# Attention with quantised side product: who casts the probabilities, and who reads P times V out of PSUM

**Trace summary.** The page is one execution under the profiler, slowest core; times in us unless marked ns, Lnnn a source line. Parts: engine busy times, 40 slices in busy tenths (PEclk is TensorE's granted clock), DMA queues, the critical chain, the costliest instruction groups (busy, mean ns, idle before and its releaser), DMA issues.

```text
span 1272.0 us, 28532 instructions
## 1 busy us (share of the span) xinstructions
PE 1244.6 (98%) x10631; PEld 679.3 (53%) x10631; DVE 1006.6 (79%) x2288; ACT 747.7 (59%) x1295; POOL 833.5 (66%) x570
## 2 busy tenths in 40 slices
PE   8999999999999999999999999999999999999999
PEld 5444444444444446555655655655555565565544
DVE  7766788899995678888898888889888888988221
ACT  5553122132321178888878877877887787887610
POOL 2243333333342169899999999999999999999800
PEclk9999999999999999999999999999999999999999
DMA  8769736365732156686753333443583563432151
GB/s 321 188 136 212 208 111 204 101 188 168 215 116 88 57 80 76 93 132 83 120 170 105 99 101 109 131 135 112 147 179 110 150 160 100 110 95 71 51 174 50
DMA packets 198921, 167.16 MB, mean 131 GB/s; under 512 B 100736, under 2 KB 158592, under 8 KB 198784
## 3 DMA queue, kind: packets, MB, share of 16 engines
q1 hardware_dynamic: 182464, 149.60, 47.3%
q10 hardware_dynamic: 16320, 15.73, 3.9%
HBM read 95.68 MB, written 55.71 MB: 119 GB/s over the span
## 4 chain that ended last, share of the span: by engine, by line
PE 83%; DVE 6%; issue 4%; ACT 3%; SPq 2%; DMA 1%; POOL 0%; DVEq 0%; ACTq 0%
PE bank L236 9%; PE bank L237 9%; PE bank L238 9%; PE bank L1274 9%; PE bank L1276 9%; PE bank L1275 9%; PE bank L891 8%; PE bank L1657 8%; PE bank L1685 6%; DVE arena L911 3%; PE bank L1686 3%; DMA arena<-in_L_attn_wv 1%; PE bank L680 1%; PE bank L682 1%; PE bank L681 1%
## 5 line engine op out<-in xcount | busy, mean ns | idle before, releaser
L1432 POOL TENSOR_TENSOR arena<-arena 128x768 f16<-128x768 f32 x384 | 621.6, 1648 | 68.9 <-ACT arena L1517 48.9
L908 DVE CUSTOM_DVE_ANT_0 bank<-bank,arena 128x128 f32<-128x128 f32 (+3 forms) x512 | 242.1, 500 | 79.5 <-PE bank L891 78.9
L1510 ACT ACTIVATE arena<-bank 128x512 f32<-128x512 f32 x448 | 263.0, 588 | 52.3 <-PE bank L1657 51.3
L1517 ACT ACTIVATE arena<-arena 128x768 f16<-128x768 f32 (+1 forms) x320 | 248.4, 776 | 6.1
L236 PE MATMUL bank<-wslot,xnT_h 128*128 128x512 f16 x632 | 239.7, 379 | 1.4 <-DVE arena L1590 1.4
L238 PE MATMUL bank<-wslot,xnT_l 128*128 128x512 f16 x632 | 238.8, 378 | 0.0
L237 PE MATMUL bank<-wslot,xnT_h 128*128 128x512 f16 x632 | 238.5, 377 | 0.0
L891 PE MATMUL bank<-arena 96*128 96x512 f16 (+3 forms) x768 | 223.0, 326 | 15.5 <-DVE arena L911 12.2
L1657 PE MATMUL bank<-arena 98*128 98x128 f16 (+3 forms) x1152 | 219.4, 271 | 0.9 <-DMA arena<-arena 0.4
L1073 POOL TENSOR_TENSOR arena<-arena 128x512 f32<-128x512 f32 x32 | 50.5, 1579 | 227.5 <-DVE arena L1139 227.4
L1274 PE MATMUL bank<-xnT_h,arena 128*128 128x512 f16 x512 | 194.1, 379 | 0.0
(11 more groups left out here) (131 smaller groups left out, 1691.1 us busy)
## 6 DMA issues: line engine op xcount, KB each, us to landing
arena<-in_L_attn_x SPq DMA_DIRECT2D x34, 256.0 KB, 3.0
arena<-v_scr SPq DMA_DIRECT2D x64, 130.0 KB, 2.5
q_scr<-arena ACTq DMA_DIRECT2D x64, 128.0 KB
w_scr<-arena SPq DMA_DIRECT2D x32, 256.0 KB, 3.3
arena<-q_scr SPq DMA_DIRECT2D x64, 128.0 KB, 2.6
arena<-k_scr SPq DMA_DIRECT2D x64, 128.0 KB, 2.5
wslot<-w_scr SPq DMA_DIRECT2D x16, 512.0 KB, 4.3
y_scr<-arena SPq DMA_DIRECT2D x32, 256.0 KB, 2.1
```

The lines of the kernel that those rows point to most:

```text
L1432: nc.gpsimd.tensor_tensor(p_l[:, n % 2, cs], p32[:, cs], p_h[:, n % 2, cs], ALU.subtract).then_inc(s_lop, 1)
L1510: act.activation(p32[:, 512 * u:512 * u + 512], src, ACT.Exp, scale=scales[n % H // HG]).then_inc(s_exp, 1)
```

**Old kernel.**

- median of three runs: 1275.4 us
- the profiled execution, its time / its span: 1273.86 us / 1272.0 us
- TensorE busy: 1244.6 us (98%)
- VectorE busy: 1006.6 us (79%)
- ScalarE busy: 747.7 us (59%)
- GpSimd busy: 833.5 us (66%)
- from 480 to 1180 us: ScalarE's two longest waits, for VectorE's mask / for TensorE: 78.4 us / 48.0 us
- from 480 to 1180 us: GpSimd waits for ScalarE's cast / VectorE's cast: 40.4 us / 14.7 us
- first stage: TensorE waits for V's weight maxima (once): 1.3 us
- first stage: TensorE waits for VectorE's diagonal, query and key scale (once): 1.2 us
- granted TensorE clock over the span: 1.000

**Task.**

```python
xn = _layernorm(x)
q, k, v = xn @ wq, xn @ wk, xn @ wv          # 32 heads of 32, rotary on q and k
scores = where(causal, einsum('bqhd,bkhd->bhqk', q, k) / sqrt(32), min)
probs = softmax(scores)
out = einsum('bhqk,bkhd->bqhd', probs, v).reshape(b, s, d) @ wo
w = dequantize(W_q, scale, zero)             # two 4-bit numbers in each int32, groups of 64
return x + out + einsum('bsi,oi->bso', xn, w)
```

**Patch.** ScalarE casts the whole of p32 in six pieces of 768 columns a head, where it did four of 768 and one of 384 and VectorE the last 1152 columns. ScalarE's two copies a head of P times V's parts from PSUM to SBUF are gone: VectorE takes reciprocals and sums straight from PSUM, one bank at a time and in other places of its order. GpSimd makes the low half of a finished group of heads ahead of the normalising. In the first stage the two small products that turn and spread the weight maxima come some chunks later.

```diff
-ACT_HIGH = 27 * P
-HIGHS = 5
+HIGHS = 6
...
                 if c == 3:
                     transposes(0)
                     transposes(1)
+                if c == 4:
 
                     pe.wait_ge(s_wmax, 1)
                     max_to_rows(pe, WV, WV + 1, banks[7])
-                if c == 4:
+                if c == 6:
                     pe.wait_ge(s_id, 13)
                     diagonal_to_all(pe, 0, WV, WV + 1, banks[7])
...
-                        if (t, n, c) == (5, 1, 3):
+                        if (t, n, c) == (5, 1, 6):
                             diagonal_to_all(pe, 1, QK[0], QK[0] + 2, banks[0])
...
             def normalise(n):
                 g = n // 4
-                wait(pool, s_osum, n + 1)
+                for half in range(2):
+                    wait(pool, s_c[half], n + 1)
...
                 if n >= 1:
                     low(n - 1, 2)
-
-                if n == LAST:
-                    group_low(high_group(n - 1))
+                    if high_group(n - 1) is not None:
+                        group_low(high_group(n - 1))
                 if n >= 2:
                     normalise(n - 2)
                 low(n, 0)
                 low(n, 1)
-                if n < LAST and high_group(n - 1) is not None:
-                    group_low(high_group(n - 1))
...
-            def copy_pv(n, half):
-                wait(act, s_pv, QT * n + 4 * (half + 1))
-                wait(act, s_osum, n - 1)
-                act.activation(c32[:, n % 2, 4 * half:4 * half + 4, :].rearrange("p t c -> p (t c)"),
-                               turn[half][:, 0:4 * VW], ACT.Copy).then_inc(s_c[half], 1)
...
             def high(n, h):
-                at, end = h * (CW // 2), min((h + 1) * (CW // 2), ACT_HIGH)
+                at, end = h * (CW // 2), (h + 1) * (CW // 2)
...
                 exps(n, 0)
-                if n >= 2:
-                    copy_pv(n - 2, 1)
                 exps(n, 1)
                 high(n, 0)
...
                 exps(n, 7)
-                if n >= 1:
-                    copy_pv(n - 1, 0)
+                high(n, 4)
                 exps(n, 8)
-                high(n, 4)
+                high(n, 5)
...
-            def high(n):
-                wait(dve, s_exp, UNITS * (n + 1))
-                nc.vector.tensor_copy(p_h[:, n % 2, ACT_HIGH:], p32[:, ACT_HIGH:]).then_inc(s_hid, 1)
-
-            def sum_parts(n):
-                for half in range(2):
-                    wait(dve, s_c[half], n + 1)
+            def sum_parts(n, half):
+
+                wait(dve, s_pv, QT * n + 4 * (half + 1))
                 wait(dve, s_norm, n - 1)
-                sums = c32[:, n % 2]
-                nc.vector.reciprocal(rsum[:, n % 2], sums[:, :, 2 * HD])
-                nc.vector.tensor_reduce(osum[:, n % 2], sums[:, :, 0:2 * HD].rearrange("p t (r d) -> p t d r", r=2),
-                                        AX.X, ALU.add).then_inc(s_osum, 1)
+                sums = turn[half][:, 0:4 * VW].rearrange("p (t c) -> p t c", c=VW)
+                ts = slice(4 * half, 4 * half + 4)
+                nc.vector.reciprocal(rsum[:, n % 2, ts], sums[:, :, 2 * HD])
+                nc.vector.tensor_reduce(osum[:, n % 2, ts], sums[:, :, 0:2 * HD].rearrange("p t (r d) -> p t d r", r=2),
+                                        AX.X, ALU.add).then_inc(s_c[half], 1)
...
                 maxima(0, 2)
-                if n >= 1:
-                    high(n - 1)
-                maxima(2, 3)
                 if n >= 2:
-                    sum_parts(n - 2)
-                maxima(3, 4)
+                    sum_parts(n - 2, 1)
+                maxima(2, 4)
                 if n + 1 < PAIRS:
                     rows_low(dve, n + 1)
...
-                maxima(6, NSEG)
+                maxima(6, 9)
+                if n >= 1:
+                    sum_parts(n - 1, 0)
+                maxima(9, NSEG)
```

More of the change, by code:

```diff
@@ L809, in build @@
         xf = words(24664, 1536).rearrange("p (k n) -> p k n", k=3)
-        c32 = words(27224, 1040).rearrange("p (k t c) -> p k t c", k=2, t=QT)
         y_last = words(4096, 4608).rearrange("p (k n) -> p k n", k=9)
@@ L829, in build @@
         s_msk = sem("diagonal_unit_masked")
-        s_hi = sem("probs_high_act_ready")
-        s_hid = sem("probs_high_dve_ready")
+        s_hi = sem("probs_high_ready")
         s_lop = sem("probs_low_pool_ready")
         s_pv = sem("pv_tile_ready")
-        s_c = [sem(f"pv_half_copied{k}") for k in range(2)]
-        s_osum = sem("head_parts_summed")
+        s_c = [sem(f"pv_half_summed{k}") for k in range(2)]
         s_norm = sem("head_normalised")
@@ L1394, in attn_sync @@
             wait(sp, s_hi, HIGHS * PAIRS)
-            wait(sp, s_hid, PAIRS)
             wait(sp, s_lop, 2 * CHUNKS * PAIRS)
@@ L1427, in low @@
                 for h in range(2):
-                    wait(pool, s_hi, HIGHS * n + min(2 * c + h + 1, HIGHS))
-                    if c == 2 and h == 0:
-                        wait(pool, s_hid, n + 1)
+                    wait(pool, s_hi, HIGHS * n + 2 * c + h + 1)
                     cs = slice(c * CW + h * (CW // 2), c * CW + (h + 1) * (CW // 2))
@@ L1504, in exps @@
                 if u % CHUNK == 0:
-                    wait(act, s_hi, HIGHS * (n - 1) + min(2 * c + 2, HIGHS))
-                    if c == 2:
-                        wait(act, s_hid, n)
+                    wait(act, s_hi, HIGHS * (n - 1) + 2 * c + 2)
                     wait(act, s_lop, 2 * (CHUNKS * (n - 1) + c + 1))
@@ L1550, in attn_act @@
                 exps(n, 7)
-                if n >= 1:
-                    copy_pv(n - 1, 0)
+                high(n, 4)
                 exps(n, 8)
-                high(n, 4)
-            copy_pv(LAST - 1, 1)
+                high(n, 5)
             group_out(14, 1, turn[0])
-            copy_pv(LAST, 0)
-            copy_pv(LAST, 1)
             group_high(15)
@@ L1624, in attn_dve @@
                 mask(n, 5)
-                maxima(6, NSEG)
+                maxima(6, 9)
+                if n >= 1:
+                    sum_parts(n - 1, 0)
+                maxima(9, NSEG)
                 if n + 2 < PAIRS:
                     row_maxima(dve, n + 2)
-            high(LAST)
-            sum_parts(LAST - 1)
-            sum_parts(LAST)
+            sum_parts(LAST - 1, 1)
+            for half in range(2):
+                sum_parts(LAST, half)
             def last_out(q, cs, bank, done):
@@ L1675, in pv @@
                     wait(pe, s_hi, HIGHS * n + HIGHS)
-                    wait(pe, s_hid, n + 1)
                     wait(pe, s_lop, 2 * (CHUNKS * n + 3))
```

**Forecast.** The prediction took TensorE as the bound, busy 98% of the span at a granted clock of 1.0. Its sum was 1275.4 - 9 + 1, about 1267 us, range 1260 to 1275.

**Outcome.** The kernel now needs 1.0% less time.

The kernel after the change took 1263.1 us (median of 4 runs, 1262.0 to 1264.1) against 1274.9 us before on the same chip (4 runs): ratio 0.9899, 95% interval 0.9884 to 0.9914. It is 11.8 us faster. The profiled execution took 1263.85 us, its span is 1262.0 us against 1272.0 us before.

The account below looks back on a forecast made before the run.

Parts of the forecast that it names:

- 9 us won in the heads: Attention stage: about two thirds of TensorE's score-bank waits were expected to go, 7 to 12 us, say 9.
- the change pays where TensorE waits for the maxima at the start of a head: Attention stage: TensorE's waits were nearly all for VectorE's maxima; weight loads waited 18.4 us, 11.9 us showing as matmul idle.
- VectorE falls behind there by its cast of 1.2 us in each head: Start of a head: VectorE's cast of the last 9 blocks, 1.2 us, stands between the second and third maximum.
- The bound taken from it: Attention stage: two thirds of the score-bank waits were expected back, 7 to 12 us.
- ScalarE would take the casts because it was idle about 2 us a head: Attention heads: ScalarE gains some 0.5 us of work a head against about 2 us idle, so should take it.
- The case that the prediction made for a slower kernel: Heads: ScalarE's wide casts delay next-head score products 0.2 us each of 64 times (13 us), ending at 1280 us; slower 0.09.
- the first stage loses about 1 us: First stage: V's weight scale ready some 2 us later, 1.2 us back at query and key scale; net 1 us slower.
- The 1.27 us wait ahead of the turned maxima: First stage: TensorE's 1.27 us wait at this place was expected to go under a chunk.
- GpSimd gains by getting its last third without waiting for VectorE: Attention heads: GpSimd gets a head's last third from ScalarE, without waiting for VectorE's next burst; no size given.

**Why the prediction was right in sign and range, and wrong in two of its terms.**

The prediction was 1267 us: 9 us won in the heads, 1 us lost in the first stage. Measured were 1263.1 us against 1274.9 us before.

**The main cause.** In every fourth head VectorE's cast of the last 1152 columns began while GpSimd was at the low half of a finished group of heads (2.14 us), and it stood until that ended: 2.60 us for 0.75 us. The maxima behind it freed TensorE's score banks late, and four heads took 46.57 us where they need 44.98 us. The change takes the cast off VectorE, and heads 16 to 61 lost 16.1 us. The reasons stand on three runs. With the cast of the old kernel written as a reduction, which GpSimd doesn't hold up, the long heads vanished, though all heads then took 11.59 us because the reduction is slower (1.34 us), and the time stayed at 1274.6 us. With GpSimd's new order alone in the old kernel the meeting moved to another head in part (1.74 us) and a third of the loss came back, 1268.3 us. With GpSimd's old order in the changed kernel nothing changed, 1263.7 us. But the casts alone, moved to ScalarE in the old kernel, gave 1269.9 us, and four heads took 45.44 us: 1.13 of the 1.59 us. The remaining 0.46 us needed the rest of the change; ScalarE was busy 11.02 of 11.86 us in the heads with a finished group there, so its two copies are the likely reason, which is argued and not shown.

**That the change pays where TensorE waits for the maxima at the start of a head: right**, and these waits in the matmul rows went from 12.2 us to 0.2 us over the whole run. **That VectorE falls behind there by its cast of 1.2 us in each head: wrong.** 1.2 us is a mean of 0.75 us and some 2.6 us; three heads of four had no such wait at all, and a cast of 0.75 us left VectorE about 0.25 us to spare, as the reduction's run shows (0.59 us more work, 0.35 us more per head). The bound taken from it was too low as well: the idle time in the rows of matmuls and weight loads gave 12 to 18 us, two thirds of which were expected back, and the distance of the heads gives 1.59 us for each group of four and shows all of it back (heads 16 to 61 gave 16.1 of 17.5 us, with 1.6 us of waits for DMAs in four heads).

**That ScalarE would take the casts because it was idle about 2 us a head: right for the plain heads, wrong for the first 14.** There it also splits V's pieces, the last cast stands ahead of that, and VectorE and TensorE wait for it in turn: 11.64 us a head for 11.24 us. With V's half ahead of the last cast those heads went back to 11.24 us and the kernel to 1255.9 us, ratio 0.9841 to before. This term was missing in the sum; heads 0 to 16 took 8.2 us less in that run than in the changed kernel, about 6.5 us by the order and 1.7 us by TensorE's clock, which stood at half (0.50) for some 3 us in head 0 of the changed kernel's trace. The case that the prediction made for a slower kernel named this kind of loss (ScalarE holding up TensorE) but for all 64 heads and at another place.

**That the first stage loses about 1 us: right in sign and mechanism, short in size.** With the two small products that turn and spread the weight maxima back in their old places the kernel took 2.1 us less than the same kernel with the new places on the same chip (1261.6 against 1263.7 us). The V weights' scale came 3.70 us behind the turned maxima instead of 2.06 us, and TensorE waited 3.9 us for the weight halves instead of 0.8 us, 3.1 us more where about 2 were expected; 1.2 us came back at the query and key scale. The prediction counted one wait behind the delay, and there are three. The 1.27 us wait ahead of the turned maxima, which was to go under a chunk, went only to 0.98 us.

**That GpSimd gains by getting its last third without waiting for VectorE: true of its waits (14.7 us for VectorE's cast from 480 to 1180 us, now none)**; what that is worth by itself no run shows. Its new order in the changed kernel is worth nothing, as it could be turned back without loss.

**How the sum came near: partly by luck.** Two errors stood against each other: the plain heads gave 16.1 us instead of 9, and the first heads and the first stage took 5.6 us instead of 1. Of these 5.6 us, 1.7 us is the half clock in head 0. It stood in three of the eight profiled executions, and there head 0 took 13.06 us. What stays open is why: TensorE had waited 1.49 us for VectorE's half of V just before, but with the old first stage in the changed kernel it waited 1.50 us at the same place, kept its full clock and took 11.39 us.

**What to carry to other kernels.**

A mean in a group's row can hide two populations: before pricing an instruction by its mean, look at its shortest and longest time, and at what the neighbour engine does in the long ones. Fast VectorE casts between SBUF tensors and GpSimd work in the same stretch are a pair to keep apart, by moving the cast to ScalarE or into GpSimd's idle time; a reduction avoids the block but may cost more than it saves. Work moved to an engine with idle time is free only where nothing tight stands behind it, so read its order in each kind of head, the rare ones too.

**What was not expected of the hardware.**

A blocked VectorE instruction shows as busy: the cast's row has 2.60 us and no idle time ahead of it. It ended 0.61 or 0.62 us after GpSimd's instruction in all 14 casts of the kernel before that met the low half of a group, and 0.62 us after one of 1.63 us with GpSimd's new order, as if it did nearly all of its 0.75 us only then. Of the same 1152 columns the cast alone took 0.75 us and the reduction 1.34 us; the Trainium skill, "VectorE: DVE Perf Modes", section "The perf-mode tier table (the rule you actually need)", puts a 32-bit copy in SBUF at twice a reduction's rate, and this trace has 1.8 times.
